# Expert rows stored as 16-bit halves and loaded transposed, in a fused attention and mixture-of-experts kernel

**Profile.** How to read it: one execution, slowest core, us unless ns; L and a number is a source line. 1 busy time by engine, 2 the same in 40 slices (tenths; PEclk the granted TensorE clock), 3 DMA queues, 4 the chain that set the end, 5 groups by cost and what they waited for, 6 DMA issues and landing times.

```text
span 2057.2 us, 57101 instructions
## 1 busy us (share of the span) xinstructions
PE 1943.0 (94%) x19223; PEld 1472.1 (72%) x19223; DVE 1406.2 (68%) x4535; ACT 1035.6 (50%) x2759; POOL 835.2 (41%) x989
## 2 busy tenths in 40 slices
PE   3999999999999999849999999999999999999998
PEld 1455555555555555427789989998998998899897
DVE  6688888888888888547975555555555555555554
ACT  1677777777777777613333333333333333333332
POOL 4567777777777777430023211112211121212122
PEclk8899999999999999859999999999999999999999
DMA  3556666656656665432226444352251252252251
GB/s 111 154 185 189 195 188 192 190 190 190 190 190 190 190 190 185 165 105 77 76 67 198 100 131 117 99 152 37 35 157 28 40 155 35 35 155 32 37 156 26
DMA packets 218339, 264.15 MB, mean 128 GB/s; under 512 B 58930, under 2 KB 198964, under 8 KB 218164
## 3 DMA queue, kind: packets, MB, share of 16 engines
q1 hardware_dynamic: 192580, 227.07, 34.2%
q0 software_dynamic: 25584, 34.75, 9.5%
HBM read 334.46 MB, written 100.31 MB: 211 GB/s over the span
## 4 chain that ended last, share of the span: by engine, by line
PE 81%; DVE 5%; issue 5%; ACT 5%; DMA 1%; SPq 1%; POOL 1%; ACTq 0%; DVEq 0%; POOLq 0%
PE pair L919 40%; PE o_ps L919 17%; PE ctx_ps L919 9%; PE misc L919 7%; PE self_ps L919 3%; PE misc L932 3%; ACT p L835 1%; DVE negall L1265 1%; PE ctx_ps L982 1%; DVE xr L1349 1%; ACT p L840 1%; ACT oT L825 1%; PE pair L947 1%; DVE gall L1317 1%; ACT xT L825 1%
## 5 line engine op out<-in xcount | busy, mean ns | idle before, releaser
L919 PE MATMUL pair<-eTh,wb 128*128 128x256 f16 (+1 forms) x4800 | 661.5, 262 | 1.5 <-DVE eTl L1503 1.5
L906 ACT ACTIVATE sg<-pair 128x256 f32<-128x256 f32 x540 | 206.9, 383 | 675.7 <-PE pair L919 675.7
L1592 DVE TENSOR_TENSOR h<-sg,pair 128x256 f32<-128x256 f32 x540 | 227.2, 421 | 429.8 <-ACT sg L906 428.6
L805 POOL DMA_INDIRECT out<-held,toki x122 | 190.3, 1560 | 755.5 <-DVE held L1514 638.4
L919 PEld LDWEIGHTS pair<-eTh,wb 128*128 128x128 f16 x4800 | 442.8, 99 | 45.7 <-DVE eTl L1503 1.9
L1265 DVE TENSOR_REDUCE negall<-pair 128x2 f32<-128x666 f32 x512 | 425.5, 833 | 69.3 <-PE pair L919 60.6
L919 PE MATMUL pair<-eTl,wb 128*128 128x256 f16 (+1 forms) x2400 | 433.6, 262 | 0.0
L835 ACT ACTIVATE p<-self_ps 128x512 f32<-128x512 f32 x512 | 305.1, 596 | 214.0 <-PE self_ps L919 205.8
L919 PE MATMUL pair<-kst,qst 48*128 48x333 f16 x1024 | 235.4, 312 | 6.2 <-DMA kst<-k_turn 4.6
L919 PEld LDWEIGHTS pair<-eTl,wb 128*128 128x128 f16 x2400 | 225.1, 98 | 22.2
L1508 DVE TENSOR_TENSOR hl<-h,hh 128x256 f16<-128x256 f32 x540 | 225.2, 417 | 0.0
(11 more groups left out here) (269 smaller groups left out, 2962.8 us busy)
## 6 DMA issues: line engine op xcount, KB each, us to landing
wb<-wsplit SPq DMA_DIRECT2D x76, 3072.0 KB, 12.9
wsplit<-wout SPq DMA_DIRECT2D x32, 768.0 KB, 3.3
kst<-k_turn SPq DMA_DIRECT2D x128, 126.0 KB, 2.5
xe<-slots SPq DMA_DIRECT2D x60, 260.0 KB, 2.9
qst<-q_turn SPq DMA_DIRECT2D x128, 96.0 KB, 2.2
k_turn<-ks SPq DMA_DIRECT2D x32, 336.0 KB, 2.9
xb<-x SPq DMA_DIRECT2D x32, 256.0 KB
q_turn<-qs SPq DMA_DIRECT2D x32, 256.0 KB, 2.1
```

What stands on the lines that cost most here:

```text
L805: pool.indirect_dma_start(out=out[:], out_offset=bass.IndirectOffsetOnAxis(ap=toki[:, t.k, s:s + 1], axis=0), in_=held[:, t.k, s], in_offs ...
L906: act.activation(sg[:, c % 2], bank[c % 4 // 2][:, c % 2, 0:TS], ACT.Silu, scale=1.0 / WS).then_inc(silu_done, 1)
L919: return pe.matmul(out_, l, r, start=start, stop=stop, **kw)
L1592: dve.tensor_tensor(h32[:, c % 2], sg[:, c % 2], bank[c % 4 // 2][:, c % 2, TS:2 * TS], ALU.mult).then_inc(mult_done, 1)
```

**Timings so far.**

| | before |
|---|---|
| median of 3 runs | 2063.0 us |
| profiled execution: time, span | 2059.11 us, 2057.2 us |
| granted TensorE clock, mean | 0.974 |
| busy in 0 to 930 us: PE, DVE, ACT, POOL | 831.34, 733.20, 626.82, 624.17 us |
| busy in 930 to 1040 us: PE, DVE, ACT, POOL | 105.51, 96.29, 33.65, 0.00 us |
| busy in 1040 to 2057 us: PE, DVE, ACT, POOL | 1006.10, 576.67, 375.12, 211.01 us |
| granted clock in the three stretches | 0.95, 0.98, 1.00 |
| weight load `wb<-wsplit` (3072 KB), issue to landing, median | 12.9 us |

**Reference program.**

```python
x = x + tanh(g_xattn[0]) * xattn(layernorm(x), ctx_2048, w_qkv, w_proj, b_proj)
x = x + tanh(g_ffn[0]) * ffn(layernorm(x), router_gate, gate_w, up_w, down_w)

def xattn(x, context, w_qkv, w_proj, b_proj):          # x (32, 256, 256), 16 heads of 16
    qkv = (x @ w_qkv.T).reshape(B, N, 3, H, D).transpose(2, 0, 3, 1, 4)
    # 77 further keys and values of each batch come from the context, put ahead of the 256
    attn = softmax(einsum('bhnd,bhmd->bhnm', q * scale, k))
    return einsum('bhnm,bhmd->bhnd', attn, v).transpose(0, 2, 1, 3).reshape(B, N, C) @ w_proj.T + b_proj

def ffn(hidden_states, router_gate, gate_w, up_w, down_w):   # 8192 tokens, 8 experts, 2 each
    probs = softmax(x @ router_gate)
    topw, topi = top_k(probs, 2); topw = topw / (topw.sum(-1) + 1e-9)
    gates = zeros((T, E)).at[arange(T)[:, None], topi].set(topw)
    top_g, tok_idx = top_k(gates.T, cap)               # the best 2560 tokens of each expert
    xe = x[tok_idx]
    h = silu(einsum('ech,ehi->eci', xe, gate_w)) * einsum('ech,ehi->eci', xe, up_w)
    ye = einsum('eci,eih->ech', h, down_w) * top_g[..., None]
    return zeros_like(x).at[tok_idx.reshape(-1)].add(ye.reshape(-1, H))
```

**Change tried.** The attention stage writes the normalised rows into a tile of their own, `xn2`, from which TensorE turns them for the router. GpSimd makes float16 high and low halves of them in the place of the 256 float32 values of a row (`split_row`, slot 32), and the scatter waits for that. In the expert stage SyncE loads only the last four float32 values of each row plainly, and the 512 float16 values by a transposing DMA straight into the layout that the gate and up products read; that load waits until the products of the tile before the previous one have been made. The turn on TensorE, the copy on ScalarE and the subtraction on VectorE are gone.

```diff
-SEL_SLOT = 41
+SEL_SLOT, ROW_SPLIT = 41, 32
...
+    @property
+    def rows(self):
+        return HS * self.blocks
...
+        xn2 = sb("xn2", [128, 2, 256])
...
-        xe = sb("xe", [128, 2, 2, ROW])
-        eTh = sb("eTh", [128, 2, 2, TS], F16)
-        eTl = sb("eTl", [128, 2, 2, TS], F16)
+        xe = sb("xe", [128, 2, 2, 4])
+        eT = sb("eT", [128, 2, 4, TS], F16)
...
+        row16, slots16 = row[:].bitcast(F16), slots.bitcast(F16)
...
                 wait(sp, gf_ready, t.n - 1)
-                sp.dma_start(xe[:, t.par, 0:t.blocks], slots[bass.ds(r0, HS * t.blocks)].rearrange("(s p) c -> p s c", p=128)
+                sp.dma_start(xe[:, t.par, 0:t.blocks], slots[bass.ds(r0, t.rows), C:ROW].rearrange("(s p) c -> p s c", p=128)
                              ).then_inc(s_xe[t.par], 16)
+                wait(sp, gu_filled, t.prev().chunk0)
+                sp.dma_start(eT[:, t.par, :, 0:t.rows], slots16[bass.ds(r0, t.rows), 0:2 * C], transpose=True).then_inc(s_xt[t.par], 16)
...
+                    pool.wait_ge(row_split, b.n + 1)
...
+            def split_row(b):
+                pool.wait_ge(row_ready, b.n + 1)
+                settle(pool, pool_waits_over)
+                split(row16[:, b.par, :, 0:C], row16[:, b.par, :, C:2 * C], xn2[:], row_high, row_split, b.n + 1)
...
+                    if n := due(b, h, ROW_SPLIT):
+                        split_row(n)
...
-            def turned_high(t):
-                act.wait_ge(et_filled, t.n + 1)
-                act.copy(eTh[:, t.par].rearrange("p k t -> p (k t)"), misc[:]).then_inc(et_hi, 1)
...
-                    last = turn(lambda t, c: row[:, b.par, t, c * 128:c * 128 + 128])
+                    last = turn(lambda t, c: xn2[:, t, c * 128:c * 128 + 128])
...
-            def turn_tile(t):
-                pe.wait_ge(s_xe[t.par], 16 * (t.half + 1))
-                wait(pe, et_lo, t.n)
-                turn(lambda s, c: xe[:, t.par, s, c * 128:c * 128 + 128], t.blocks).then_inc(et_filled, 1)
...
-                                     lambda k: eTh[:, t.par, k, 0:cols], lambda k: eTl[:, t.par, k, 0:cols])
+                                     lambda k: eT[:, t.par, k, 0:cols], lambda k: eT[:, t.par, 2 + k, 0:cols])
...
-                            pe.wait_ge(et_lo, t.n + 1)
+                            pe.wait_ge(s_xt[t.par], 16 * (t.half + 1))
...
-                    if c == t.chunks // 2 and not (isinstance(t.n, int) and t.n >= NT - 1):
-                        turn_tile(t.next())
...
+                            wait(dve, row_split, n.n)
+                            if not (isinstance(n.n, int) and n.n == 0):
+                                dve.wait_ge(filled, use(n.prev(), "row") + 1)
-                        link.note(dve.tensor_scalar(row[:, n.par, t, 0:C], xr[:, n.par, t], mv2[:, t, 0:1], rs2[:, t:t + 1], ALU.subtract, ALU.mult))
+                        link.note(dve.tensor_scalar(xn2[:, t], xr[:, n.par, t], mv2[:, t, 0:1], rs2[:, t:t + 1], ALU.subtract, ALU.mult))
...
-            def turned_low(t):
-                dve.wait_ge(et_hi, t.n + 1)
-                dve.tensor_tensor(eTl[:, t.par].rearrange("p k t -> p (k t)"), misc[:], eTh[:, t.par].rearrange("p k t -> p (k t)"),
-                                  ALU.subtract).then_inc(et_lo, 1)
...
+                    dve.wait_ge(s_xe[par], 16 * (t.half + 1))
```

More of the change, by code:

```diff
@@ L420, in flamingo_block @@
         s_wl = [sem("expert_w0"), sem("expert_w1"), sem("expert_w2")]
-        s_xe = [sem("slots_loaded0"), sem("slots_loaded1")]
+        s_xe = [sem("tails_loaded0"), sem("tails_loaded1")]
+        s_xt = [sem("turned_rows_loaded0"), sem("turned_rows_loaded1")]
+        row_high, row_split = sem("row_high"), sem("row_split")
         gu_filled, silu_done, mult_done, hhi_done, hlo_done = (
             sem("gu_filled"), sem("silu_done"), sem("mult_done"), sem("hhi_done"), sem("hlo_done"))
-        et_filled, et_hi, et_lo = sem("et_filled"), sem("et_high"), sem("et_low")
         y_filled, y_out, gf_ready, s_add = sem("y_filled"), sem("y_out"), sem("gf_ready"), sem("rows_added")
@@ L899, in tile @@
                 if first:
-                    return turned_high(t.next())
+                    return
                 for c in range(t.chunks):
@@ L910, in tile @@
                         high(t, c - 1)
-                    if c == t.chunks // 2 and not (isinstance(t.n, int) and t.n >= NT - 1):
-                        turned_high(t.next())
             tiles(tile)
@@ L926, in three, with turn @@
                 return last
-            def turn(src, blocks=2):
+            def turn(src):
                 for k in (0, 1):
-                    for t in range(blocks):
+                    for t in (0, 1):
                         last = pe.transpose(misc[:, k * 256 + t * 128:k * 256 + t * 128 + 128],
@@ L1155, in tile @@
                     pe.wait_ge(s_gtc, 1)
-                    return turn_tile(t.next())
+                    return
                 for c in range(t.chunks):
@@ L1552, in gates @@
                 e_t, th, ct = (a[:, bass.ds(t.n, 1)] for a in (texp, thr_t, cut_t))
-                tok, g0, g1, e0 = (xe[:, par, :, C + k] for k in range(4))
+                tok, g0, g1, e0 = (xe[:, par, :, k] for k in range(4))
                 link.wait()
                 if step == 0:
+                    dve.wait_ge(s_xe[par], 16 * (t.half + 1))
                     if t.n >= HOLD + 5:
@@ L1583, in tile @@
                 if first:
-                    return turned_low(t.next())
+                    return
                 early = isinstance(t.n, int) and t.n < HOLD
@@ L1608, in tile @@
                     if c == 3 and early:
-                        dve.tensor_copy(tails[:, t.n], xe[:, t.par, :, C:ROW]).then_inc(gf_ready, 1)
+                        dve.wait_ge(s_xe[t.par], 16 * (t.half + 1))
+                        dve.tensor_copy(tails[:, t.n], xe[:, t.par]).then_inc(gf_ready, 1)
                     elif gates_at <= c < gates_at + 4 and not early and not last:
@@ L1614, in tile @@
                         search(u, 2)
-                    if c == t.chunks // 2 and not (isinstance(t.n, int) and t.n >= NT - 1):
-                        turned_low(t.next())
                     if early:
```

**Predicted.** The prediction took TensorE to bound the expert stage, busy 1006 of the last 1017 us. Its sum was 2063 - 30 (turn) + 4 (waits) + 4 (GpSimd's work) = 2041 us, forecast as 2040, range 2028 to 2100.

**Effect.** Run time went down by 1.7%.

The changed kernel takes 2027.55 us (median of three runs, 2026.17 to 2028.46), 0.9832 of the time before, 95% interval [0.9816, 0.9848]: 35 us less. Timed again later beside a new set of runs of the kernel before, it took 2028.75 us against 2059.68, 0.9847 [0.9834, 0.986]: 31 us less. The first three runs of the kernel before lay high: 28 later ones, in two sets, have medians of 2059.92 and 2059.68 us.

A forecast was written before the change was run, and what follows sets the result against it.

The forecast's parts named there:

- main term: Expert stage, TensorE: removing the turn of the rows saves 0.44 us per full tile, 0.22 per half tile, 30 us in all.
- The 8 us allowed for added costs: Two allowances: 4 us for waits in the expert stage, 4 us for VectorE and the scatters in the attention stage.
- the copy on ScalarE and the subtraction on VectorE cost nothing: Expert stage: both operations go as well, but cost nothing before the change, so removing them gains 0 us.
- The allowance of 4 us for GpSimd's added work: Attention stage: 57 us of added GpSimd work in 32 batches, mostly hidden; 4 us slower through VectorE and the scatters.
- The allowance of 4 us for waits: Expert stage: the transposing load stays hidden at up to twice the plain load's time; 4 us of waits allowed.
- The strongest way to slower: Expert stage: transposing load of some 11 us, about 85 us of waits behind 15 half tiles, 2118 us; slower overall 0.32.

**Why the prediction was right in its main term, and too dear in the small ones.**

I forecast 2040 us, 23 us less than before, with a range from 2028 to 2100; measured were 2027.55 us, half a microsecond below the range, and 2028.75 us in a second set. The way and the mechanism were right: the expert stage is bound by TensorE, and the change takes TensorE work out of it. The 8 us allowed for added costs were mostly not needed, so the time came out at the low end.

- **The main cause is the turn that TensorE no longer does.** The forecast was 30 us, 0.44 us per full tile and 0.22 per half tile, by the start times of the instructions behind the turn and not by the durations of the passes, which overlap. With the same passes put back into the changed kernel, on data that nobody needs and with no copy, wait or subtraction, the time went up to 2054.1 us, by 25 to 28 us of the 31 to 35 gained. The Trainium skill, "TensorE: Matmul & The Clock Gate", section "Part 4: PE-mode transpose", gives about 275 ns for one 128x128 transpose of bf16 in a kernel, most of it access latency. The trace agrees with the duration (272 ns, for float32 rows), and also shows why it is not the price: four of them in a row delay what follows by 440 ns.
- **That the copy on ScalarE and the subtraction on VectorE cost nothing failed, by about 3 us.** The prediction gave no row for it; over the whole expert stage it looks right, since VectorE is little more than half busy there. In the first seven tiles, though, VectorE also runs the search for the gate limits and is busy for 86 of 95 us (945 to 1040 us), and TensorE waits for its counts. With the copy and subtraction put back in those seven tiles alone this stretch grew from 114.8 to 117.8 us, and the kernel took 2031.7 us against 2028.8 beside it (the intervals of these two overlap; the stretch is the clearer sign). With them back in all tiles the kernel took 2035.9 us, 7 to 10 more than the changed one; what the other 4 to 7 us are stays open. Its trace has 3.7 us of waits that look like weights landing late, and kernels without these operations have some of them too. The turn itself accounts for another 1.8 us beside the search (116.7 us with it back, 114.9 without).
- **The allowance of 4 us for GpSimd's added work had the wrong sign in the kernel before.** With the split added alone to it, the time fell to 0.9982 [0.997, 0.9994] of it, and a batch of attention went from 25.63 to 25.5 us. VectorE's operation on the gates took 1058 ns before and takes 226 ns after (227 ns with the split alone). Before, it started at 583.84 us, just after a GpSimd subtraction that ran from 583.73 for 1.15 us, and ended with it; behind it VectorE went without a pause through row maxima to the residual, for which TensorE waits. With the split the subtraction starts 1.1 us after that operation, and VectorE has idle time ahead of the row maxima and of the residual. Other operations of VectorE now meet GpSimd instead (one of 148 ns takes 472), but at places where TensorE waits less: 4.6 us instead of 7.1 for the residual in 19 batches, which is all of the difference between the batches. That added GpSimd work shortens the batch is shown; that the gate operation is what matters is read from the traces, and no run moved it alone. The Trainium skill, "SBUF — State Buffer", section "SBUF: two separate sides", says that VectorE and GpSimd share one pair of ports as an exclusive lock, held for a whole instruction, when VectorE reads two SBUF operands and GpSimd reads SBUF; the trace agrees, with 1058 ns for an operation that takes 226 where it does not meet the subtraction. In the changed kernel 28 to 32 shorter batches would give 3 to 4 us, but attention ends only 1.5 us earlier, which is within the spread of six traces that have the changed attention stage (908.7 to 911.7 us, against 911.1 before). Part is lost ahead of the steady state (the x split, GpSimd's splitting of a batch's input, runs at 210.6 us, at 208.6 before), and why was not tried.
- **The allowance of 4 us for waits was enough.** The transposing load lands in 3.2 us, hardly more than the plain one (2.8 us), and TensorE waits 1.9 us in all for it behind the first tile, both times at a change of expert, where two weight loads of 3 MB stood ahead and 9 to 10 us passed from issue to landing. The copy out and the subtraction ahead of the first product are gone too: 16.2 us from the end of routing to that product, 17.6 before.
- **The strongest way to slower did not occur.** I said that a load four times as long, some 11 us, would stall each full tile behind one of the 15 half tiles by 5 to 6 us, 85 us in all. The load lands in a median of 3.2 us, and no run had a load of 11 us behind every half tile. With four loads ahead of every tile, which take 5.2 us to issue where no weights are in front, the kernel took 2088 us, about 60 more. TensorE did wait for rows at full tiles behind half tiles, but by 0.2 us or nothing where no weights had been loaded just before. Waits of 8.3 and 8.4 us came where two weight loads of 3 MB stood ahead in SyncE's queue; there three of the loads took 12.28 us to issue instead of 3.94. All waits behind the first tile, those that look like late weights among them, are 45 us, and 4 more lie ahead of the first product. TensorE's granted clock was 0.98 and not 1.00 in that run's tiles, since products behind an 8 us wait ran at a granted clock of 0.50 (2.74 us for twelve, 1.47 at the full clock).

So the sum: 25 to 28 for the turn, 3 for the copy and subtraction beside the search, about 1 ahead of the first product and 0 to 4 in attention, less 2 for waits, 27 to 34 us, for 31 to 35 measured. The forecast had 30, less 8.

**What to carry to other kernels.**

Where one engine bounds a stage and is never idle, price what is taken from it by the start times of what follows, and believe that number: 25 to 28 us came back of 30 forecast. Judge "this engine has room" for each stretch apart: beside a side task in seven of 75 tiles 1.3 us of work per tile (0.59 on ScalarE, 0.68 on VectorE) cost 3 us in all, while in the other tiles no cost could be put down to it. When a transfer moves into a queue that also carries rare large transfers, look at the places where those stand ahead of it, above all two at once, and not at the average tile.

**What the runs showed of the hardware.**

A transposing load of 256 float16 rows of 512 (256 KB) from DRAM lands in a median of 3.2 us and holds the issuing queue for 1.25 us; four in a row follow each other every 1.3 us. With two weight loads of 3 MB in front, a single one held the queue for up to 3.7 us and landed after up to 9.8 us (4.7 and 10.5 in a second trace). More work on GpSimd made a stage bound by other engines faster by 0.1 us per batch: some operations of VectorE last several times as long when they meet a GpSimd operation (1058 ns and 226, 472 and 148), and the added work moved where they meet.
